# Sequence stage in pairs of tiles, experts begun in early blocks, half blocks for the rests

## The edit

- The loop over tiles is written out, and two tiles make a pair for the stages behind the scan. In a pair, output row p holds one chunk of either tile, so that both `y_cross` of a pair stand side by side on TensorE.
- `y_intra` is made transposed, with 16 columns of `xz` (both chunks of a head) as weights, and is turned back by `y_back`. Roots come from ScalarE as logarithm and exponential, where GpSimd had a power.
- The preparation goes in groups of tiles between the first tiles.
- Pairs 0 to 4 are counted first. A first table from them gives 25 blocks of experts, which run while pairs 6 and 7 are finished; a second table gives the rest.
- 64 blocks of 128 rows are full; what is left goes to 8 mixed blocks, each of two halves of 64 rows with an expert each.

```diff
-HEADS = (0, 1, 2, 3, 8, 9, 10, 11, 4, 5, 6, 7, 12, 13, 14, 15)
-NBLK = S * TOPK // P + E - 1
-NBP = NBLK + 1
+NP = NT // 2
+NA, NB = 4, 10
+NF, NM = S * TOPK // P, E // 2
+NBLK = NF + NM
+EARLY = 5
+NE = (EARLY * 2 * P * TOPK - E * (P - 1)) // P + 1
+NBF = NF - NE
+NBP = NF + 2 * NM
+HB = P // 2
...
+            def y_intra(t):
+                pe.wait_ge(s1["b_act"], made["project"])
+                after(s1["yit_act"], t)
+                made["y_intra"] += 1
+                for a in (0, 2, 1, 3):
+                    if a < 2:
+                        pe.wait_ge(s1[f"sm{a}_dve"], t + 1)
+                    for c_ in range(4):
+                        h = 4 * a + c_
+                        m = mm(bank[0][32 * c_:32 * c_ + NC * HD, a * Q:(a + 1) * Q], xz[t % 4][:, h * NC * HD:(h + 1) * NC * HD],
+                               sc[t % 4][:, h, :], start=True, stop=True, skip_group_check=True)
+                m.then_inc(s1["yi_mm"], 1)
+
+            def y_back(t):
+                s = t % 2
+                y = bank[5][s * Q:(s + 1) * Q, 0:NC * D].rearrange("p (q a c w) -> p q a c w", q=NC, a=4, c=4)
+                pick = ident.rearrange("p (c z q w) -> p q c z w", c=4, z=2, q=NC)[:, :, :, 0, :]
+                pe.wait_ge(s1["yit_act"], t + 1)
+                for a in range(4):
+                    m = mm(y[:, :, a, :, :], yiT[t % 2][:, a * Q:(a + 1) * Q], pick, start=False, stop=(a == 3),
+                           skip_group_check=True)
+                m.then_inc(s1["y_mm"], 1)
...
+            for s in range(1, NP):
+                tile(project, 2 * s, first=2)
+                tile(project_cb, 2 * s, first=4)
+                tile(scores, 2 * s - 1)
+                pair(y_transpose, s - 2)
+                tile(y_cross, 2 * s - 2)
+                tile(y_cross, 2 * s - 1)
+                pair(out_product, s - 2)
+                tile(y_intra, 2 * s - 2)
+                tile(scores, 2 * s, first=2)
+                if s == EARLY + 2:
+                    early_counts()
+                tile(project, 2 * s + 1, first=3)
+                pair(x2_transpose, s - 2)
+                tile(states, 2 * s, first=2)
+                pair(router, s - 2)
+                tile(y_intra, 2 * s - 1)
+                tile(project_cb, 2 * s + 1, first=3)
+                tile(states, 2 * s + 1, first=3)
+                tile(y_back, 2 * s - 2)
+                tile(y_back, 2 * s - 1)
...
             def hidden(b):
...
+                if b.mixed():
+                    for f in range(FB):
+                        for h, wh in enumerate((w, w1d[b.slot(RB)])):
+                            m = mm(hidden_bank(u)[:, f * P + h * HB:f * P + (h + 1) * HB], wh[:, f * P:(f + 1) * P],
+                                   xbT[u][:, h * HB:(h + 1) * HB], start=True, stop=True, skip_group_check=True)
+                    m.then_inc(s3["h_mm"], 1)
+                    return
...
             def expert_out(b):
                 u = b.slot(2)
+                if b.mixed():
...
+                    for f in range(FB):
+                        for h in range(2):
+                            m = mm(out_bank(u)[h * HB:(h + 1) * HB, :], hT[u][:, f * P + h * HB:f * P + (h + 1) * HB],
+                                   w2d[u][:, f, :] if h else w2s[:, bass.ds(ex, 1), f, :], start=(f == 0), stop=(f == FB - 1),
+                                   skip_group_check=True)
...
+            rows_transpose(Step(0, 4, 2, True))
+            hidden(Step(0, 4, 1, True))
+            y_transpose(7)
+            expert_out(Step(0, 4, 0, True))
+            out_product(7)
+            moe(2)
+            for b in range(3, 7):
+                moe(b)
+            x2_transpose(7)
+            moe(7)
+            router(7)
+            moe(8)
+            moe(9)
+            positions(7)
+            counts()
+            for b in range(10, 16):
+                moe(b)
+            blocks()
+            for b in range(16, NE):
+                moe(b)
+            pe.wait_ge(tab_done, 2)
+
+            run_steps(pe, step3, NF - 1, 4, LO3, N3, first=NE)
...
+            def take_w2(b):
+                if not b.mixed():
+                    return
...
+                ex = expert_at(mybir.EngineType.Activation, b.entry(1))
+                act(w2d[b.slot(2)][:].rearrange("p f d -> p (f d)"), w2s[:, bass.ds(ex, 1), :, :].rearrange("p o f d -> p (o f d)"),
+                    cp).then_inc(s3["w2_act"], 1)
...
+            ready(6)
+            for i in range(2 * TOPK):
+                send_one(6, i)
+            last_root()
+            for b in range(7):
+                moe(b)
+            last_gates()
+            ready(7)
+            for i in range(2 * TOPK):
+                send_one(7, i)
+                moe(7 + i)
```

More of the change, by code:

```diff
@@ L72, in dma, with mixed, entry, rows_got @@
         return 16 * (turn + 1) if self.peeled else self.base * (16 * (self.unroll // ring)) + 16 * (turn + 1)
+    def mixed(self):
+        return self.peeled and self.off >= NF
+    def entry(self, h):
+        return NF + 2 * (self.off - NF) + h
+    def rows_got(self, ring):
+        if not self.mixed():
+            return self.dma(ring)
+        return 16 * (NF // ring) + 32 * ((self.off - NF) // ring + 1)
     def live(self, n):
@@ L79, in had, with run_steps @@
         return not self.peeled or self.off >= k
-def run_steps(eng, body, n, unroll, lo, last, top=None):
+def run_steps(eng, body, n, unroll, lo, last, top=None, first=0):
     hi = lo + (n - lo) // unroll * unroll
-    for s in range(lo):
+    for s in range(first, lo):
         if top and s % unroll == 0:
@@ L127, in const_table @@
     cols["tokid"] = cols["tokid"].reshape(P, NT * TOPK)
+    half = (p >= NF) * 1.0
+    place = p - NE - NBF * half
     cols["part"] = p * 1.0
-    cols["part128"] = p * 128.0
-    cols["mhalf"] = np.full((P, 2), -0.5)
+    cols["part_rows"] = p * float(P)
+    cols["mhalf"] = np.full((P, 1), -0.5)
+    cols["euler"] = np.full((P, 1), np.e)
+    cols["part64"] = p % HB * 1.0
+    cols["place"] = place
+    cols["rows"] = place * (P - HB * half)
+    cols["nlen"] = HB * half - P
+    cols["of_full"] = 1.0 - 3.0 * half
+    cols["of_half"] = half
     at, out, n = {}, [], 0
@@ L199, in block_and_moe @@
-        used[0] = 0
-        xT = two("xT", [D, P])
+            return ring(2, name, shape, dt)
+        sc01 = [view(H, Q) for i in range(2)]
+        cbd = [view(2, NC, HQ * Q) for i in range(2)]
+        cb = [view(4, P) for i in range(4)]
+        sc = sc01 + [view(H, Q) for i in range(2)]
         bs = two("bs", [P, H * NS])
[L202 to L205, removed]
+        xz = ring(4, "xz", [P, NC * D])
@@ L206, in block_and_moe @@
+        yiT = two("yiT", [P, NC * D])
         st = two("st", [P, 2, D // 2])
[L207 to L215, removed]
@@ L229, in block_and_moe @@
[L229 to L232, removed]
+        hs = ring(4, "hs", [P, NC, 2, D // 2])
+        yr, yg, yT, res, x2T = (two(n, [P, NC, D]) for n in ("yr", "yg", "yT", "res", "x2T"))
+        ysq = sb("ysq", [P, NC, D])
+        ss, lns, rs, lnv, rv, xq = (two(n, [P, NC]) for n in ("ss", "lns", "rs", "lnv", "rv", "xq"))
@@ L288, in block_and_moe @@
[L288 to L293, removed]
+        Z_BANKS, DT_BANKS = (6, 1, 6, 1), (6, 1)
@@ L308, in block_and_moe, with tile, pair, expert_at @@
         block = ctx.enter_context(nc.Block())
-        N1, N3 = NT + 6, NBLK + 2
-        LO1, LO3 = 8, 8
+        LINKS_DG = 15
+        N3, LO3 = NBLK + 2, (NE + 7) // 4 * 4
+        DT_GROUPS = ((0, NA), (NA, NT))
+        GROUPS = ((0, NA), (NA, NB), (NB, NT))
+        def tile(stage, t, first=0):
+            if first <= t < NT:
+                stage(t)
+        def pair(stage, m_, first=0):
+            if first <= m_ < NP:
+                stage(m_)
         def expert_of(engine, b):
+            return expert_at(engine, b.val())
+        def expert_at(engine, k):
             _, regs = nc.values_load_multi_w_load_instructions(
-                tbi[0:1, 0, bass.ds(b.val(), 1)], engines=[engine], min_val=0,
+                tbi[0:1, 0, bass.ds(k, 1)], engines=[engine], min_val=0,
                 max_val=E - 1, skip_runtime_bounds_check_because="the table holds counts cut to E - 1")
@@ L340, in _ @@
             sp.wait_ge(tab_done, 1)
+            sp.wait_ge(s1["yi_mm"], NT - 2)
             for k in range(TOPK):
-                for j in range(2):
-                    sp.wait_ge(sent[k][j], 16 * (NT // 2))
+                sp.wait_ge(sent[k], 16 * 2 * EARLY)
             def rows_in(s):
@@ L348, in rows_in @@
                     return
+                if b.peeled and b.off == NE:
+                    sp.wait_ge(tab_done, 2)
+                    for k in range(TOPK):
+                        sp.wait_ge(sent2[k], 16 * (NT - 2 * EARLY))
                 if b.had(RB):
@@ L369, in _, with after, dt_products @@
             mm = pe.matmul
+            def after(done, n):
+                if n > 0:
```

(352 more changed lines are left out.)

1346 lines of the change are left out of this document (771 added, 575 removed).

## The computation

```python
proj = x @ W_in.T                       # xp, z, B, C, dt_low
dt = softplus(dt_low @ dt_W.T + dt_b); dA = dt * -exp(A_log)
dAcs = cumsum(dA within chunks of 64)
scores = einsum('bcihn,bcjhn->bcijh', C, B) * exp(dAcs_i - dAcs_j) * causal * dt
y_intra = einsum('bcijh,bcjhp->bcihp', scores, xp)
h_states = scan over chunks of (chunk_decay * h + chunk_state)
y_cross = einsum('bcthn,bchnp,bcth->bcthp', C, h_states, exp(dAcs))
y = y_intra + y_cross + xp * D_param
y = y / rms(y) * norm_w * silu(z)
x = layernorm(x + y @ W_out.T)
logits = -dist2(x, keys) + x @ rw.T + rb; topv, topi = top_k(logits, 4)
out = sum over the 4 of softmax(topv) * (gelu(x @ w1[e].T + b1[e]) @ w2[e].T + b2[e])
x = layernorm(x + out)
```

## The kernel as it stood

| | before |
|---|---|
| median of the runs | 363.5 us |
| profiled execution: time, span | 364.69 us, 362.9 us |
| TensorE matmul busy | 313.5 us, 86% |
| VectorE busy | 220.4 us, 61% |
| ScalarE busy | 215.5 us, 59% |
| GpSimd busy | 168.1 us, 46% |
| mean granted TensorE clock | 0.901 |

### Profiler output for the unedited kernel

The page is one execution under the profiler, slowest core; times in us unless marked ns, Lnnn a source line. Parts: engine busy times, 40 slices in busy tenths (PEclk is TensorE's granted clock), DMA queues, the critical chain, the costliest instruction groups (busy, mean ns, idle before and its releaser), DMA issues.

```text
span 362.9 us, 12594 instructions
## 1 busy us (share of the span) xinstructions
PE 313.5 (86%) x3276; PEld 279.0 (77%) x3277; DVE 220.4 (61%) x1039; ACT 215.5 (59%) x779; POOL 168.1 (46%) x187
## 2 busy tenths in 40 slices
PE   5889999999999989521299999999999999999590
PEld 5867777777677777410199999999999999998480
DVE  1534687888887986455536655666556665662181
ACT  2375366556554552221068888888888888885042
POOL 0000021767566676677216555555555555565051
PEclk9998999999987985555579999999999999999896
DMA  6999600111001111111112222222221222210682
GB/s 202 282 377 363 297 3 2 42 42 50 32 32 40 40 40 43 33 47 57 49 38 78 71 71 63 57 74 70 73 75 54 76 70 68 64 63 6 209 311 58
DMA packets 26218, 33.77 MB, mean 93 GB/s; under 512 B 4507, under 2 KB 18868, under 8 KB 25808
## 3 DMA queue, kind: packets, MB, share of 16 engines
q1 hardware_dynamic: 19440, 23.61, 20.9%
q0 software_dynamic: 4576, 8.80, 6.8%
q10 hardware_dynamic: 2176, 1.05, 1.0%
HBM read 22.45 MB, written 11.96 MB: 95 GB/s over the span
## 4 chain that ended last, share of the span: by engine, by line
PE 46%; POOL 3%; DMA 3%; issue 2%; DVE 1%; ACT 1%; SPq 0%; ACTq 0%; POOLq 0%; DVEq 0%
PE bank L557 20%; PE bank L567 19%; PE bank L548 2%; POOL xrows L1198 2%; PE bank L593 2%; PE bank L596 1%; DMA w1s<-yrows 1%; DMA xrows<-rows,sli 1%; DMA yrows<-shared,idi 1%; POOL yrows L1213 1%; DMA shared<-xrows 0%; ACT w2s L1167 0%; SPq L353 0%; PE bank L510 0%; PE bank L504 0%
## 5 line engine op out<-in xcount | busy, mean ns | idle before, releaser
L1213 POOL DMA_INDIRECT yrows<-shared,idi x79 | 81.0, 1025 | 80.9 <-ACT shared L1152 48.7
L1142 ACT ACTIVATE shared<-bank,shared 128x128 f32<-128x128 f32 x316 | 90.1, 368 | 25.5 <-PE bank L557 25.5
L557 PE MATMUL bank<-shared 128*128 128x128 f32 x632 | 85.2, 279 | 0.0
L567 PE MATMUL bank<-w2s,shared 128*128 x632 | 84.3, 277 | 0.4 <-ACT shared L1142 0.4
L1198 POOL DMA_INDIRECT xrows<-rows,sli x64 | 63.0, 984 | 34.3 <-issue 27.9
L557 PEld LDWEIGHTS bank<-shared 128*128 128x128 f32 x632 | 78.5, 195 | 0.0
L567 PEld LDWEIGHTS bank<-w2s,shared 128*128 128x128 f32 x632 | 77.7, 194 | 0.6 <-issue 0.6
L963 DVE COPY shared<-w1s 128x644 f32 x79 | 43.4, 549 | 38.7 <-issue 38.0
L442 PEld LDWEIGHTS bank<-xz,shared 64*64 64x64 f32 x1024 | 38.3, 145 | 7.5 <-issue 1.3
L442 PE MATMUL bank<-xz,shared 64*64 64x8 f32 x1024 | 43.7, 208 | 0.0
L1182 POOL TENSOR_TENSOR rs<-ms,cst 128x1 f32<-128x1 f32 x16 | 9.3, 578 | 59.2 <-DVE ms L766 57.6
(11 more groups left out here) (168 smaller groups left out, 454.9 us busy)
## 6 DMA issues: line engine op xcount, KB each, us to landing
shared<-xrows SPq DMA_DIRECT2D x79, 70.0 KB
w1s<-in_w1T SPq DMA_DIRECT2D x1, 4128.0 KB, 25.2
w2s<-in_w2T SPq DMA_DIRECT2D x1, 4096.0 KB, 23.1
w1s<-yrows SPq DMA_DIRECT2D x8, 512.0 KB, 7.7
yrows<-shared,idi POOLq DMA_INDIRECT x79, 2.3
xrows<-zrow SPq DMA_DIRECT2D x1, 1120.0 KB, 13.5
xT_all<-in_xT SPq DMA_DIRECT2D x4, 256.0 KB, 4.0
x_all<-in_x SPq DMA_DIRECT2D x1, 1024.0 KB, 8.2
```

The lines of the kernel that those rows point to most:

```text
L557: m = mm(bank[1 + u][:, f * P:(f + 1) * P], w[:, f * P:(f + 1) * P], xbT[u][:, :], start=True, stop=True)
L567: m = mm(bank[5 + u][:, 0:D], hT[u][:, f * P:(f + 1) * P], w2s[:, bass.ds(ex, 1), f, :], start=(f == 0), stop=(f == FB - 1))
L1142: m = act(hT[u][:, f * P:(f + 1) * P], bank[1 + u][:, f * P:(f + 1) * P], ACT.Gelu, bias=w[:, F + f:F + f + 1])
L1213: po.indirect_dma_start(out=yrows, out_offset=bass.IndirectOffsetOnAxis(ap=idi[r][:, 0:1], axis=0), in_=yw[r][:, :], in_offset=None, bound ...
```

## Timing with the edit

Run time went down by 13.1%.

The changed kernel takes 316.0 us (median of four runs, 314.61 to 317.21) against 363.37 us: 0.869 of before, 95% interval 0.865 to 0.873. The profiled execution took 316.31 us, its span is 314.5 us.

A forecast was written before the change was run, and what follows sets the result against it. TensorE was taken to bound the old kernel almost everywhere, VectorE the changed tiles. Tiles 18, preparation 14 and hollow 33, less 8 among the blocks, made 57 us off 363.5: 306 us, between 287 and 324.

The forecast's parts named there:

- the hollow: Stretch before the experts, 36 us: 25 blocks begin while the last two pairs are routed, saving 33 us.
- Tiles and hollow together: Sequence loop plus the stretch before the experts: 18 us from sixteen tiles and 33 us from early blocks.
- The preparation: Loads and table work filling the stretch of 20 to 40 us: moves under the first tiles, 14 us saved.
- The tiles: Sequence loop: from an estimated 7.0 us a tile to 5.9, so sixteen tiles save 18 us.
- `y_intra`: In each tile on TensorE: 64 records become 32 plus eight to turn back, 1.0 to 1.5 us saved.
- "VectorE then binds": Sequence loop: after the `y_intra` saving VectorE sets the pace, its four 684 ns masks a pair staying; 5.9 us a tile.
- The experts: Expert stage: 64 full and 8 mixed blocks, 150 us against 149; late sends and tables between blocks cost 8 us.
- 6 for GpSimd: Among the first expert blocks: GpSimd's 16 late sends, 1002 ns each, give back 6 us.
- 2 for VectorE: Among the first expert blocks: VectorE's tables in between cost perhaps 2 us.
- The mixed blocks: Expert stage: eight gelus instead of four and a w2 copy, about 3.7 us on ScalarE for each of 8.
- The end: Final stage after the experts: stays as it is, no saving.
- The strongest way to the other side: Rival: early blocks starve 33 us, mixed blocks take 5.5 us (15 us more), pairs no faster: 366 us; no chance given.

## Review

### Why the prediction was right in its range and 10 us too hopeful

**The main cause: blocks of experts in the hollow.** From the last tile's projection to the first expert product 53.0 us passed before and 13.8 after: 39.2 of the 48.4 us by which the span shrank. Not all of that was hollow. The stretch before, after, and in a run with all routing, sends and tables put back before the first block (length, busy time of TensorE, its weight loads, VectorE, ScalarE, GpSimd, then TensorE's granted clock, DMA share, GB/s):
```profile
127.20:180.20 53.00, 26.53 (x304) 19.71 (x304) 31.68 (x192) 14.14 (x62) 33.22 (x38) 0.56 0.13 45
```
```profile
114.70:128.50 13.80, 10.75 (x170) 8.53 (x169) 12.25 (x69) 5.47 (x20) 8.21 (x9) 0.91 0.21 64
```
```profile
114.70:158.30 43.60, 16.65 (x190) 11.86 (x189) 27.65 (x157) 9.73 (x33) 26.13 (x27) 0.63 0.16 50
```
TensorE was idle for 26.5 us of it before, for 3.1 after, and for 27.0 with the routing put back. That run took 335.7 us instead of 316.0, and its stretch 43.6 us. So the early blocks take 29.8 us off the stretch, 23.9 of it idle time. The blocks then run 8.7 us slower beside the routing, so the overlap is worth about 21 of the 47 us. (That run still builds both tables, and has pair 7's last roots on ScalarE where the changed kernel has them on GpSimd.) The other 27 us are read from the marks; no run takes the pairs, the preparation or the mixed blocks back alone.

The other 9.4 us, the shorter tail of the pairs, are no idle time won: TensorE's busy time fell, from 26.5 to 16.7 us. Before, the last tiles' products ran at half the clock (granted 0.50, 1.2 GHz, from 136 to 149 us, after TensorE had been busy 1.42 of the 2 us from 132 to 134): sixteen records of `y_intra` took 1.03 us there and 0.64 at the full clock. In the other two kernels the granted clock was 1.00 until 125 us. How much of the 9.4 us is the clock and how much the cheaper products, no run separates.

The prediction gave the hollow 33 of 36 us, counted from 144 us, where it took the tiles to end; the mark used here is earlier, so part of the 39.2 us belongs to its tiles. Tiles and hollow together were forecast at 51 us, and gave 8.6 + 39.2 = 47.8.

**The preparation was mis-sized.** The prediction took the tiles to start at 32 us and gave 14 us back. In the trace before, the first tile's projection stands at 23.8 us and tile 4's at 44.5; after, at 15.9 and 40.6. The preparation did move under the first tiles, but it takes its time there: 3.9 us by tile 4, and 1.9 by tile 5 (51.4 to 49.5). This is the term that failed most, by 10 us, nearly the whole excess of the forecast. It was read wrongly from the stretch of 20 to 40 us, in which four tiles already had their projections (23.8, 27.5, 32.3 and 38.0 us). Tile 4's projection before, then after:
```profile
44.45 1.05 PE L410 MATMUL bank<-xT_all,winT 128*128 128x128 f32 x8
```
```profile
40.61 1.05 PE L539 MATMUL bank<-xT_all,winT 128*128 128x128 f32 x8
```
The errors cancel in part: 10.1 us too much for the preparation and 3.2 for tiles and hollow stand against 3.2 too little for the experts and 1.5 for the end.

**The tiles were mis-sized too.** `y_intra` itself saved what was forecast, at the upper end of 1.0 to 1.5 us a tile: 64 records of 41 ns (35.8 us for 866) became 32 of 20 ns (9.0 us for 448) and eight for turning back (7.2 us for 112), 2.6 us down to 1.2. The Trainium skill (TensorEngine Tiling (Array Packing), Performance Considerations) says that a product of one column takes as long as one of 60, and lists swapping the operands with column tiles for a narrow moving side. The trace fits: 8 moving columns became 64, in four groups of 32 output rows, and a record of 64 columns lasts 220 ns beside 205 for one of 8, while records in a row came every 20 ns instead of every 41. But the skip term, 0.64 us a pair, came into the loop from the preparation, which the prediction overlooked, and the pair settled at 12.87 us, 6.43 a tile, where 5.9 was forecast (before, most tiles followed each other by 7.0 to 7.5). "VectorE then binds" was half right: one engine's list does not hold the pair. Leaving out TensorE's products of the skip term, 0.64 us, moved the pair by 0.07 us, leaving out VectorE's addition of it, 0.42 us, by 0.23, both by 0.50. TensorE's list and a round trip through VectorE and ScalarE are of nearly one length. From tile 4 to tile 15 the loop gave 8.6 us, where 18 were forecast for sixteen tiles, 12.4 for these eleven. Counted from tile 5 it is 10.6 us, because the tiles of a pair are not evenly spaced; what the preparation loses by that mark the tiles gain. An estimated 3 us of it is the clock of this execution: before, two tiles took 9.4 and 8.1 us where the granted clock was 0.84 and 0.82 (100 to 120 us), and after it was 1.00 there.

**The experts came out well for mixed reasons.** The sum had 8 us more, measured are 4.8. Blocks 0 to 22 took 52.4 us (128.45 to 180.82) where 22 blocks at 1.895 us take 41.7: 10.7 us more, where 8 were forecast. TensorE was idle for only 4.65 us of that time (busy 47.72 of 52.37); the rest is other work, such as pair 7's products, and the low clock of the first blocks. By place: blocks 16 to 22, beside pair 7's sends, took 2.1 us more, blocks 10 to 16, beside the second table, 3.3, and blocks 0 to 10 the other 5.3. The forecast had 6 for GpSimd, at 1002 ns a send, a price read off the scatters; sends in a row follow each other by 1.27 us. It had 2 for VectorE, and the blocks beside the table alone took more. There TensorE waits for its w1 copy, which stands behind the table's steps in VectorE's list. TensorE of the changed kernel, start, length and idle time before:
```profile
159.45 1.13 PE L752 MATMUL bank<-shared 128*128 128x128 f32 x8 [0.50 <-issue]
...
162.26 1.13 PE L752 MATMUL bank<-shared 128*128 128x128 f32 x8 [0.67 <-issue]
```
VectorE's copies, which end just ahead of these:
```profile
158.78 0.57 DVE L1450 COPY shared<-w1s 128x644 f32 x1 [0.36 <-issue]
...
161.66 0.50 DVE L1450 COPY shared<-w1s 128x644 f32 x1 [0.36 <-issue]
```
The profile calls these waits "issue"; the two lists side by side show the copy. The mixed blocks were over-priced at 3.7 us, and ScalarE does not hold them. They follow each other by 3.02 us (269.28, 272.30, 275.31 us), which is TensorE's list: 1.73 us of products with w1, 1.02 with w2 and 0.27 for turning the rows. Among them TensorE is never idle, ScalarE is:
```profile
270.00:280.00 10.00, 10.00 (x110) 9.22 (x108) 6.33 (x23) 8.93 (x36) 3.44 (x4) 1.00 0.09 24
```
A gelu of 64 columns takes 329 ns beside 368 for 128, as forecast nearly no less, but gelus in a row overlap: eight take 1.75 us. Eight mixed blocks are 24.2 us, where fifteen more full ones would be 28.4; no run with full blocks alone was made.

**The end** gave 1.5 us; the prediction had nothing there.

The strongest way to the other side (starved early blocks, mixed blocks of 5.5 us, pairs no faster) did not come: of the 33 us of starving, at most 10.7 came, and the pairs did run faster.

### What to carry to other kernels

A stretch in which the main engine is idle because of a chain of small steps can be filled with work whose inputs are already complete: here a table from a part of the tokens. Count what the filler loses beside the chain, since both stand in the same in-order lists: 29.8 us won, 8.7 given back. Before a preparation is called hidden, read the marks of the first tiles, not a busy share; and before one engine is called the limit, see whether a second loop of the same length stands behind it. And a stretch that looks like a hollow is to be split into idle and busy time first: here half of it was products, most of them at half the clock.

### What was not expected of the hardware

- TensorE was busy 18.81 of 20 us in the pairs, and still 0.64 us less work a pair changed the period by 0.07 us. The Trainium skill (Trainium Kernel Development and Optimization, Performance Expectations) calls the matmul busy time a bad measure of how close a kernel is to its limit, since matmuls are pipelined. Here too the share did not name the limit, though what the runs show behind it is the second loop; they do not test the pipelining.
- The switch of ScalarE's table between the last `inv_rms` and the first gelu took 1.28 us and stood on the chain of waits (130.71 to 131.99 us), with the gelus 0.13 us behind it. The Trainium skill (ScalarE: Activation LUTs, What ACT_TABLE_LOAD costs) has 1283 ns for it, which agrees, and a drain of 1380 ns more, which does not show here: the exponential before it ended at 130.70 us.
- In the run with everything before the blocks, TensorE stood at half its clock from 128 to 158 us (granted 0.50, 1.2 GHz; 6.30 of 30 us busy), and the w1 products of the first block took 1.71 us in the chain of waits where later ones take 0.89. In the changed kernel the granted clock was 0.81 from 120 to 130 us, and the w1 products of its first two blocks lasted 1.93 us where later ones last 1.06.
